# Moving attention's small products, score splits, row tiles and late mixings in a fused adaptive-convolution and FFN kernel

### What is the reference?

```python
h = gelu(cond @ W0 + b0, approximate=False)          # 32 x 128
h = gelu(h @ W1 + b1, approximate=False)
att = softmax(h @ W2 + b2)                           # 32 x 8
agg_w = einsum('bk,koi->boi', att, weight_k)         # 32 x 128 x 128
agg_b = att @ bias_k
c = einsum('boi,bih->boh', agg_w, x) + agg_b[:, :, None]

hits = softmax(c @ centroids.T / 0.1) > 0.01
query_sel = any(hits, axis=1); cluster_sel = any(hits, axis=0)
row_sel = cluster_sel[assignments]
dense = c @ weight.T + bias
out = x + where(query_sel[:, None] & row_sel[None, :], dense, 0)
```

### What was edited?

TensorE no longer waits for the small inputs before its first step, but at step 2, where the first small product now stands; the second moves from step 3 to 4, and ScalarE's two activations from steps 2 and 4 to 3 and 5. The row tiles of the first sixteen loads move from steps 20 to 80 to steps 44 to 81, and every row sum stands 8 steps behind its load instead of 5. The split of the dots (DT_AT) is at one step behind the last dots product of a pair instead of two. In phases 2, 3 and 5 the mixing of a phase's last unit moves from 9 to 12 steps behind its end and its finish from 10 to 13; the stores of such second units move from 14 to 16 steps. The mixing of the last unit but one moves from 9 to 7 steps behind its end, and its finish leaves the list of steps and is interleaved with the two halves of the last unit on VectorE.

```diff
@@ -98,12 +98,19 @@
 X_SPLIT_AT.update({1: 1, 11: 2, 14: 3, 27: 4, 28: 5, 34: 6})
 MIX_AT = after(5, 9)
 FINISH_AT = after(6, 10)
+for n in SECOND:
+    if n % UNITS == UNITS - 1:
+
+        MIX_AT[END[n] + 12] = MIX_AT.pop(END[n] + 9)
+        FINISH_AT[END[n] + 13] = FINISH_AT.pop(END[n] + 10)
 X_LOAD_AT = after(1, 1)
 STORE_AT = after(2, 2)
 FIN_LOAD_AT = after(4, 4)
 C_LOAD_AT = after(6, 8)
-FIN_STORE_AT = after(10, 14)
-MIX_AT[END[LAST - 1] + 9] = MIX_AT.pop(END[LAST - 1] + 5)
+FIN_STORE_AT = after(10, 16)
+
+MIX_AT[END[LAST - 1] + 7] = MIX_AT.pop(END[LAST - 1] + 5)
+del FINISH_AT[END[LAST - 1] + 6]
 
 
 W_PURE = {"load": (84, 88, 92, 96, 100, 104, 118, 120), "split": (91, 95, 117, 119, 121, 123, 130, 133)}
@@ -126,14 +133,14 @@
     W_SPLIT_AT[at] = (0, kt)
 
 ROWS = 32
-ROWS_LOAD_AT = {20 + 4 * i if i < 16 else 138 + 3 * (i - 16): i for i in range(ROWS)}
-ROWS_SUM_AT = {at + 5: i for at, i in ROWS_LOAD_AT.items()}
+ROWS_LOAD_AT = {44 + 5 * i // 2 if i < 16 else 138 + 3 * (i - 16): i for i in range(ROWS)}
+ROWS_SUM_AT = {at + 8: i for at, i in ROWS_LOAD_AT.items()}
 
 DOTS = [12 + 38 * i // 16 if i < 16 else 4 * i - 14 for i in range(4 * UNITS)]
 DOTS_AT = {at: i for i, at in enumerate(DOTS)}
 DX_AT = {(DOTS[i - 2] + 2 if i >= 2 else 9 + 2 * i): i for i in range(4 * UNITS)}
 SCORED = [DOTS[4 * pair + 3] for pair in range(UNITS)]
-DT_AT = {at + 2: pair for pair, at in enumerate(SCORED)}
+DT_AT = {at + 1: pair for pair, at in enumerate(SCORED)}
 TURN_AT = {at + 5: pair for pair, at in enumerate(SCORED)}
 XC_AT = {at + 7: pair for pair, at in enumerate(SCORED)}
 MIX_DOTS_AT = {at + 11: pair for pair, at in enumerate(SCORED)}
@@ -774,11 +781,11 @@
             for at in range(LENGTH):
                 if at in W_SPLIT_AT:
                     split_w(*W_SPLIT_AT[at])
-                if at == 2:
+                if at == 3:
                     act.wait_ge(h1_made, 1)
                     act.wait_ge(small_in_done, 16)
                     nc.scalar.activation(h1[:, :], h1_ps, ACT.Gelu, bias=b0_sb).then_inc(h1_ready, 1)
-                if at == 4:
+                if at == 5:
                     act.wait_ge(h2_made, 1)
                     nc.scalar.activation(h2[:, :], h2_ps, ACT.Gelu, bias=b1_sb).then_inc(h2_ready, 1)
                 if at == 5:
@@ -896,22 +903,61 @@
-            def finish(f):
+            def add_dense(f):
...
+            def mask_dense(f):
...
+            def add_residual(f):
...
+            def combine_half(c):
+                slot, loads, stores, before = PLAN[LAST, 0]
+                dve.wait_ge(half_made, c + 1)
+                dve.wait_ge(c_in[slot], 16 * loads)
+                nc.vector.tensor_tensor(c_buf[:, slot, BANKS[c]], c_buf[:, slot, BANKS[c]], z_of(LAST)[:, c, :],
+                                        ALU.add).then_inc(block_ready, 1)
+
+            def split_half(c):
+                dve.wait_ge(z_hi_ready, FINAL + 1 + c)
+                nc.vector.tensor_tensor(z_lo[:, BANKS[c]], c_buf[:, FINAL_SLOT, BANKS[c]], z_hi[:, BANKS[c]].bitcast(F32),
+                                        ALU.subtract).then_inc(z_lo_ready, 1)
+
+            def add_half(c):
+                t = temp[:, FINAL % 2, BANKS[c]]
+                dve.wait_ge(offset_ready, FINAL + 1)
+                dve.wait_ge(dense_made, FINAL + 1 + c)
+                nc.vector.tensor_tensor(t, t, e_ps[:, c, :], ALU.add).then_inc(dense_drained, 1)
+
+            def mask_half(c):
+                b = batch_of(FINAL)
+                a, _ = columns_of(FINAL)
+                t = temp[:, FINAL % 2, BANKS[c]]
+                dve.wait_ge(dense_drained, FINAL + 1 + c)
+                nc.vector.scalar_tensor_tensor(out=t, in0=t, scalar=query_sel[:, b:b + 1],
+                                               in1=row_mask[:, a + c * BANK:a + (c + 1) * BANK], op0=ALU.mult,
+                                               op1=ALU.mult).then_inc(masked_ready, 1)
+
+            def residual_half(c):
+                slot = FINAL % FIN_RING
+                dve.wait_ge(masked_ready, FINAL + 1 + c)
+                dve.wait_ge(fin_in[slot], landed(FINAL, FIN_RING))
+                nc.vector.tensor_tensor(fin[:, slot, BANKS[c]], fin[:, slot, BANKS[c]], temp[:, FINAL % 2, BANKS[c]],
                                         ALU.add).then_inc(fin_ready, 1)
 
             def split_dots_x(i):
@@ -1012,7 +1058,10 @@
                 if at in W_SPLIT_AT:
                     split_w(*W_SPLIT_AT[at])
                 if at in FINISH_AT and FINISH_AT[at] // UNITS in BLOCK:
-                    finish(place(FINISH_AT[at]))
+                    f = place(FINISH_AT[at])
+                    add_dense(f)
+                    mask_dense(f)
+                    add_residual(f)
                 if at == 5:
                     dve.wait_ge(c_hi_ready, 1)
                     nc.vector.tensor_tensor(c_w[:, :, 1, :], c_raw[:, :, :], c_w[:, :, 0, :].bitcast(F32),
@@ -1092,32 +1141,20 @@
                     for c in range(2):
                         a = half * HALF + c * BANK
                         nc.vector.tensor_copy(row_mask[:, a:a + BANK], z_of(f"mask{half}")[:, c, :]).then_inc(mask_ready, 1)
-
-            b = batch_of(FINAL)
-            a, _ = columns_of(FINAL)
-            slot, loads, stores, before = PLAN[LAST, 0]
-            fin_slot = FINAL % FIN_RING
             make_offset(FINAL)
-            for c in range(2):
-                dve.wait_ge(half_made, c + 1)
-                dve.wait_ge(c_in[slot], 16 * loads)
-                nc.vector.tensor_tensor(c_buf[:, slot, BANKS[c]], c_buf[:, slot, BANKS[c]], z_of(LAST)[:, c, :],
-                                        ALU.add).then_inc(block_ready, 1)
-                dve.wait_ge(z_hi_ready, FINAL + 1 + c)
-                nc.vector.tensor_tensor(z_lo[:, BANKS[c]], c_buf[:, slot, BANKS[c]], z_hi[:, BANKS[c]].bitcast(F32),
-                                        ALU.subtract).then_inc(z_lo_ready, 1)
-                t = temp[:, FINAL % 2, BANKS[c]]
-                dve.wait_ge(offset_ready, FINAL + 1)
-                dve.wait_ge(dense_made, FINAL + 1 + c)
-                nc.vector.tensor_tensor(t, t, e_ps[:, c, :], ALU.add).then_inc(dense_drained, 1)
-                dve.wait_ge(dense_drained, FINAL + 1 + c)
-                nc.vector.scalar_tensor_tensor(out=t, in0=t, scalar=query_sel[:, b:b + 1],
-                                               in1=row_mask[:, a + c * BANK:a + (c + 1) * BANK], op0=ALU.mult,
-                                               op1=ALU.mult).then_inc(masked_ready, 1)
-                dve.wait_ge(masked_ready, FINAL + 1 + c)
-                dve.wait_ge(fin_in[fin_slot], landed(FINAL, FIN_RING))
-                nc.vector.tensor_tensor(fin[:, fin_slot, BANKS[c]], fin[:, fin_slot, BANKS[c]], t,
-                                        ALU.add).then_inc(fin_ready, 1)
+            combine_half(0)
+            add_dense(FINAL - 1)
+            split_half(0)
+            mask_dense(FINAL - 1)
+            add_residual(FINAL - 1)
+            add_half(0)
+            combine_half(1)
+            mask_half(0)
+            split_half(1)
+            residual_half(0)
+            add_half(1)
+            mask_half(1)
+            residual_half(1)
 
         @block.tensor
         def _(pe):
@@ -1187,7 +1224,6 @@
                                             onehot[rows, c * BANK:(c + 1) * BANK], start=True, stop=True)
                 last.then_inc(mask_made, 1)
 
-            pe.wait_ge(small_in_done, 16)
             for at in range(LENGTH):
                 n, kt, banks = STREAM[at]
                 ph, u = divmod(n, UNITS)
@@ -1220,9 +1256,10 @@
                 elif u == UNITS - 1:
                     last.then_inc(w_used, 1)
 
-                if at == 0:
+                if at == 2:
+                    pe.wait_ge(small_in_done, 16)
                     nc.tensor.matmul(h1_ps, w0_sb, cond_sb, start=True, stop=True).then_inc(h1_made, 1)
-                if at == 3:
+                if at == 4:
                     pe.wait_ge(h1_ready, 1)
                     nc.tensor.matmul(h2_ps, w1_sb, h1[:, :], start=True, stop=True).then_inc(h2_made, 1)
                 if at == 8:

```

More of the change, by code:

```diff
@@ L897, in make_offset @@
                                                in1=rb[:, 1, :], op0=ALU.mult, op1=ALU.add).then_inc(offset_ready, 1)
-            def finish(f):
-                b = batch_of(f)
-                a, e = columns_of(f)
-                slot = f % FIN_RING
+            def add_dense(f):
                 dve.wait_ge(offset_ready, f + 1)
@@ L906, in finish @@
                                         ALU.add).then_inc(dense_drained, 1)
+            def mask_dense(f):
+                b = batch_of(f)
+                a, e = columns_of(f)
                 dve.wait_ge(dense_drained, f + 1)
@@ L911, in finish @@
                                                op1=ALU.mult).then_inc(masked_ready, 1)
+            def add_residual(f):
+                slot = f % FIN_RING
```

(3 more changed lines are left out.)

### What did one profiled run look like?

The page is one execution under the profiler, slowest core; times in us unless marked ns, Lnnn a source line. Parts: engine busy times, 40 slices in busy tenths (PEclk is TensorE's granted clock), DMA queues, the critical chain, the costliest instruction groups (busy, mean ns, idle before and its releaser), DMA issues.

```text
span 1481.4 us, 16739 instructions
## 1 busy us (share of the span) xinstructions
PE 1411.7 (95%) x6420; PEld 1166.8 (79%) x6420; DVE 1091.1 (74%) x1148; ACT 394.5 (27%) x500; POOL 1.6 (0%) x12
## 2 busy tenths in 40 slices
PE   6969999999999999999999998999999999899997
PEld 4757888788888788887888887888878888788885
DVE  5676667766675787988978887445588888887775
ACT  5344434445333211222211121011121121211110
POOL 0000000000000000000000000000000000000000
PEclk9989999999999999999999999999999999999998
DMA  7545553556444887988878988899897786866642
GB/s 274 194 165 187 190 195 125 195 205 220 173 160 145 316 285 266 342 302 326 308 268 318 358 319 311 315 327 344 271 354 251 258 305 209 319 236 226 223 140 93
DMA packets 112593, 370.92 MB, mean 250 GB/s; under 512 B 12529, under 2 KB 24961, under 8 KB 112513
## 3 DMA queue, kind: packets, MB, share of 16 engines
q1 hardware_dynamic: 112512, 369.84, 69.2%
HBM read 281.70 MB, written 88.09 MB: 250 GB/s over the span
## 4 chain that ended last, share of the span: by engine, by line
PE 78%; DVE 10%; DMA 5%; issue 4%; ACT 2%; SPq 1%; DVEq 0%; ACTq 0%
PE z_ps L1212 68%; PE e_ps L1176 6%; PE e_ps L1135 4%; DMA w_raw<-in_w 3%; DVE x_lo L850 2%; DVE w_raw L857 1%; ACT x_hi L698 1%; DMA w_raw<-in_w_rows 1%; DVE dx_lo L924 1%; DVE w_lo L862 1%; DVE c_buf L874 1%; DMA packed<-in_small 1%; ACT w_hi L712 1%; DVE temp L909 1%; DVE agg_w L981 0%
## 5 line engine op out<-in xcount | busy, mean ns | idle before, releaser
L1212 PE MATMUL z_ps<-w_hi,x_hi 128*128 128x512 f32 x1792 | 562.4, 394 | 16.1 <-DMA packed<-in_small 14.8
L1212 PE MATMUL z_ps<-w_lo,x_hi 128*128 128x512 f32 x1792 | 557.5, 392 | 0.0
L1212 PE MATMUL z_ps<-w_hi,x_lo 128*128 128x512 f32 x1792 | 556.2, 391 | 0.0
L1212 PEld LDWEIGHTS z_ps<-w_hi,x_hi 128*128 128x128 f32 x1792 | 331.6, 190 | 81.3 <-DMA packed<-in_small 14.8
L1212 PEld LDWEIGHTS z_ps<-w_lo,x_hi 128*128 128x128 f32 x1792 | 338.8, 189 | 72.1
L1212 PEld LDWEIGHTS z_ps<-w_hi,x_lo 128*128 128x128 f32 x1792 | 338.4, 189 | 71.5
L698 ACT CAST x_hi<-x_raw 128x1024 fp32r<-128x1024 f32 x80 | 84.2, 1052 | 594.1 <-PE z_ps L1212 569.7
L874 DVE TENSOR_TENSOR c_buf<-c_buf,z_ps 128x1024 f32<-128x1024 f32 x95 | 114.4, 1218 | 93.4 <-PE z_ps L1212 90.7
L905 DVE TENSOR_TENSOR temp<-temp,e_ps 128x1024 f32<-128x1024 f32 x63 | 76.8, 1219 | 77.6 <-PE e_ps L1176 77.2
L1176 PE MATMUL e_ps<-z_hi,agg 128*128 128x512 f32 x256 | 94.5, 410 | 19.1 <-DVE z_lo L883 13.0
L850 DVE TENSOR_TENSOR x_lo<-c_buf,x_hi 128x1024 fp32r<-128x1024 f32 x31 | 38.0, 1225 | 93.5 <-ACT x_hi L698 93.5
(11 more groups left out here) (104 smaller groups left out, 842.6 us busy)
## 6 DMA issues: line engine op xcount, KB each, us to landing
x_raw<-in_xT SPq DMA_DIRECT2D x190, 512.0 KB, 6.6
w_raw<-in_w SPq DMA_DIRECT2D x96, 512.0 KB, 5.6
c_buf<-partial_m SPq DMA_DIRECT2D x64, 512.0 KB, 6.2
fin<-in_x SPq DMA_DIRECT2D x64, 512.0 KB, 5.4
out<-fin SPq DMA_DIRECT2D x63, 512.0 KB, 3.5
partial_m<-c_buf SPq DMA_DIRECT2D x32, 512.0 KB, 2.9
w_raw<-in_w_rows SPq DMA_DIRECT2D x32, 512.0 KB, 5.2
partial_n<-c_buf SPq DMA_DIRECT2D x32, 512.0 KB, 4.2
```

Source lines behind the costliest of these rows:

```text
L1212: last = nc.tensor.matmul(z_of(n)[:, c, :], xt[:, s, kt * P:(kt + 1) * P], wt[:, j % W_RING, c * BANK:(c + 1) * BANK], start=(kt == 0 and ...
```

### How fast was the old version?

| what | value |
|---|---|
| time, median of 3 runs | 1490.57 us (1485.64 to 1491.29) |
| the profiled execution's own time | 1483.14 us |
| its span | 1481.4 us |
| TensorE busy | 1411.7 us (95%) |
| VectorE busy | 1091.1 us (74%) |
| ScalarE busy | 394.5 us (27%) |
| granted TensorE clock, mean | 0.987 |
| granted clock, 0 to 40, 40 to 80, 80 to 120, 120 to 200 us | 1.00, 0.95, 0.88, 1.00 |
| TensorE busy in those stretches | 25.2 of 40, 31.6 of 40, 32.9 of 40, 76.1 of 80 us |
| TensorE busy from 1440 to 1482 us | 30.3 of 42 us, clock 0.88 |

### Did it help?

Faster: a run takes 3.4% less time than it did.

The changed kernel takes 1438.24 us (median of 4 runs, 1434.42 to 1442.40) where the kernel before takes 1488.44 us (4 runs) beside it: the ratio is 0.9663, with a 95% interval from 0.9626 to 0.9701. It is faster by about 50 us.

The account below looks back on a forecast made before the run. The prediction took TensorE, busy for 95% of the span, to bound the kernel, with 69.7 us idle. Its terms, 3 + 22 + 4 + 8 + 4 = 41 us off 1490.6, gave about 1450 us, range 1438 to 1464.

Parts of the forecast that it names:

- the scores: Scoring stretch: of TensorE's 27.9 us of waits for dt_lo in 15 places, 22 us come back, plus about 4 from clock.
- Two causes: Waits for dt_lo: row-tile loads hold ScalarE's row sum (two over 7 us); VectorE makes mixed weights first (thirteen, about 1 us).
- the clock: Scoring stretch: clock stood at 0.88 between 80 and 120 us instead of 1; about 4 us expected back.
- The start: Kernel start: without TensorE's wait for small inputs until 14.8 us, a lead of about 3 us comes and lasts.
- The phase ends: Ends of phases: mixing three steps (about 4 us) later removes 8 of the 13.0 us of waits for z_lo.
- The end: Last unit: its first half is combined about 4 us earlier and the second wait is filled; 4 us counted.
- The strongest way to a slower time: VectorE, blocked earlier, delays x_lo and weight splits; waits return with low clock, 1489 us; chances: within 0.5% 0.04, slower 0.02.

### Why the prediction held, and where its sum was off

The forecast was 1450 us with a range of 1438 to 1464 us; 1438.24 us were measured, 0.24 us inside its lower edge. It summed four gains of 3, 26, 8 and 4 us to 41 us, where 50 us were measured. The two traces show 3.1, 36.6, 1.2 and 5.8 us, 46.7 together. That the sum came near is in part luck: one term was 10.6 us too small and another 6.8 us too large.

**Main cause: the scores, forecast 26 us, found 36.6.** TensorE stood 27.9 us in 15 places for dt_lo, the low part of a pair's dots. Two causes were named and both are shown. With dt_lo alone put back behind the mixed weights of a batch on VectorE, the kernel took 1462.07 us; with the row tiles alone put back into the dense stretch, where ScalarE stood 17.9 us for their loads, it took 1454.42 us; with both back 1476.09 us, against 1438.24 us with both moved. That is 38 of the 50 us. The mechanism was right and two terms were too small. The prediction let 5.9 of the 27.9 us stay and left out another wait of 1.2 us for xc, since it expected transfers and the splits of x to keep some; in the changed kernel no dots matmul waits for dt_lo at all and TensorE is busy for 200.00 of the 200 us from 200 to 400. And it took 4 us for the clock, which gave 8.1: the same matmuls of this stretch kept TensorE busy for 394.03 us before and 385.95 us after. The granted clock was 0.89 from 60 to 120 us and is 1.00 now, and the forecast left out the smaller waits, which cost clock too: from 120 to 460 us it was 0.99 before and with dt_lo put back, and is 1.00 with dt_lo early, whether the row tiles are moved or not.

**The shares of the two causes.** The prediction gave the row tiles the two waits of 7 us and the order of VectorE the thirteen of about 1 us. With the dots' split back and the row tiles still moved the waits were 17.4 us in 14 places, the longest 3.6; with the row tiles back and the split still early they were 7.9 us in 2 places, the longest 5.0. So the two long waits had both causes in them. The chain of the first shows it: ScalarE's row sum could begin only at 69.1 us, and VectorE then made mixed weights from 75.3 to 78.1 us before dt_lo at 79.4.

**The start, forecast 3 us, found 3.1.** TensorE begins at 8.4 instead of 14.8 us, the tile 1 of x is still ready only at about 17 us, and the first dots matmul comes at 32.1 instead of 35.2. That an earlier first matmul is worth less than half of its 6.4 us was the right reading. That the lead lasts to the end, as the prediction expected, is not shown: this part was not undone alone, and with the split of the dots and the row tiles both put back the dots began 2.4 us earlier than in the kernel before and yet ended at the same time (458.5 and 458.3 us), at a clock of 0.86 against 0.89 from 60 to 120 us.

**The phase ends, forecast 8 us, found 1.2.** This step failed. Mixing the last unit of a phase later was to take away TensorE's waits for z_lo, and it did, from 13.0 to 1.9 us. But a wait of 12.5 us for x_lo stands at the fourth step of phase 5 (phases counted from 0) that the kernel before did not have. The prediction took a wait on another engine for a loss that is won back once it is removed, without asking what limits the phase that follows. Phase 4 loads and stores two partial results per unit beside two tiles of x, and the DMA engines are busy for 78% to 98% of each 20 us of it. With half the bytes of its stores left out the wait was gone and the kernel took 1423.74 us, so transfers hold this stretch: loads stand on SyncE behind the landing of the stores, the weights of phase 5 come late, and VectorE makes that x_lo behind them.

Two things made the 12.5 us. TensorE's own time for phase 4 fell from 185.1 to 179.8 us, and those 5.3 us were given back at x_lo. With the mixing and the output stores put back phase 4 took TensorE 188.1 us and the wait was 5.0, but x_lo was ready 197.3 us after the phase began against 196.4 in the changed kernel: the wait for z_lo removed in phase 4 bought next to nothing. In phase 3, which no such wait follows, the gain stayed (202.4 us before, 197.9 after). And the transfers themselves were slower: in the kernel before x_lo was ready after 189.0 us, just as TensorE came for it. That the output stores are later is not the reason (with them alone put back the wait was 11.3 us and the kernel took 1435.73 us), nor is the late mixing, by the 197.3 us. What is not settled: why the same transfers took some 7 us longer than in the kernel before, and how much time the phase ends gained in all, since 1444.48 us with them put back has an interval that overlaps the changed kernel's.

**The end, forecast 4 us, found 5.8.** The first half of the last unit used to be combined 12.5 us behind the combine of the unit before it (1454.5 and 1467.02 us) and is now combined 6.8 us behind it (1413.6 and 1420.42 us), since the finish of the unit before no longer stands in front on VectorE. What follows it takes as long as ever, 14.4 us before and 14.3 now, so the combine that comes sooner is all of the gain. Of the 5.8 us TensorE's idle time behind the combine of the last unit but one gave 3.9 (11.1 to 7.2 us), near the 4 forecast, and its busy time 1.9 (15.8 to 13.9 us, at a clock of 0.83 and 0.88), which the forecast had at nothing. This is read from the two traces; that part was not undone alone.

The strongest way to a slower time was that VectorE, blocked a step earlier, would delay x_lo and the weight splits. In the scoring stretch that did not come: VectorE waits 27.2 us for dt_hi in nine places from 120 to 460 us, and TensorE waits for VectorE only once between its first and its last dots matmul, for 0.5 us. The wait for x_lo that did come back, in phase 5, came from transfers.

### What carries over to other kernels?

Where each engine works off a fixed order, look for a short operation that another engine waits for standing behind long ones that can come later: here 0.4 us of work behind 6 us cost 24 us of kernel time, of which 17.4 us are 14 waits and most of the rest is the clock. A load with slack belongs outside the densest stretch, since an engine that stands on it holds everything behind it. Before counting a removed wait as a gain, read what limits the next stretch; if it is transfers, the wait may only move there.

### What did the runs show of the hardware?

The clock gave back more than its worst stretch shows: TensorE's busy time for the same 6420 matmuls fell by 10.1 us, 8.1 of them in the scoring stretch, where the granted clock had been 0.89 for 60 us and 0.99 for the rest. Few and short waits were enough for this: with dt_lo put back, 17.4 us of waits in 14 places came with 7.3 us more of busy time. Landings depend on what else is in flight: stores and loads of one partial result took 5.0 us (median) between 840 and 1080 us before and 7.1 us after the change, with the same transfers; with half the bytes in its stores 4.3 us. The chip also shows more spread in this kernel than the effects of its smaller parts: four runs of one kernel lay between 1438.92 and 1449.62 us, so differences under about 6 us were read from traces, not from times, and of each kernel one execution was traced.
